# A fixed order of steps, planned with another rehearsal and other ranks

**Profile.** One profiled execution on the slowest core, in us unless ns is written; L12 is line 12 of the kernel. 1 busy time (PEld: TensorE's weight loads), 2 busy tenths in 40 slices (PEclk: granted clock), 3 DMA queues, 4 the chain that ended last, 5 costly groups with the idle time before them and its releaser, 6 DMA issues.

```text
span 388.1 us, 7062 instructions
## 1 busy us (share of the span) xinstructions
PE 354.8 (91%) x2560; PEld 167.8 (43%) x2560; DVE 248.0 (64%) x340; ACT 203.6 (52%) x282; POOL 79.6 (21%) x135
## 2 busy tenths in 40 slices
PE   1999798897998999999999999999988988999984
PEld 0557464554444445443444443334343433434331
DVE  1697897874136565767787776667686767651015
ACT  2454522325665345563465657666657446765841
POOL 4023331202221122122201303031210301114130
PEclk9999999998799999999999999999999969999999
DMA  8500462003112220222110222212030000000002
GB/s 263 210 27 3 125 104 46 5 5 112 19 33 37 44 41 15 38 43 41 25 23 3 36 61 59 42 58 42 29 73 0 6 0 5 2 1 3 2 0 110
DMA packets 11920, 17.36 MB, mean 45 GB/s; under 512 B 2352, under 2 KB 4144, under 8 KB 11888
## 3 DMA queue, kind: packets, MB, share of 16 engines
q1 hardware_dynamic: 10544, 16.26, 17.9%
q10 hardware_dynamic: 1344, 0.66, 0.6%
HBM read 8.26 MB, written 2.36 MB: 27 GB/s over the span
## 4 chain that ended last, share of the span: by engine, by line
PE 82%; DVE 5%; ACT 4%; DMA 3%; issue 3%; SPq 2%; POOL 0%; ACTq 0%; DVEq 0%
PE bank L934 18%; PE bank L896 13%; PE bank L920 13%; PE bank L865 11%; PE bank L951 8%; PE bank L978 7%; PE bank L902 4%; DVE m_neg L767 3%; PE bank L884 2%; PE bank L942 2%; SPq L515 2%; DMA w_qkv<-L_attn_Wv 2%; ACT probs L670 2%; DMA qst<-q_high 1%; PE bank L966 1%
## 5 line engine op out<-in xcount | busy, mean ns | idle before, releaser
L767 DVE TENSOR_REDUCE m_neg<-bank 128x2 f32<-128x1024 f32 (+3 forms) x160 | 176.0, 1117 | 72.6 <-PE bank L902 44.6
L670 ACT ACTIVATE probs<-bank 128x1024 f32<-128x1024 f32 (+2 forms) x160 | 147.5, 939 | 90.2 <-PE bank L920 89.5
L896 PE MATMUL bank<-kst,qst 48*128 48x512 f32 (+3 forms) x384 | 78.1, 415 | 4.6 <-ACT probs L670 1.9
L934 PE MATMUL bank<-probs,v_all 128*32 128x512 f32 (+3 forms) x768 | 80.4, 501 | 0.2
L920 PE MATMUL bank<-qst,kst 50*128 50x512 f32 (+3 forms) x384 | 70.6, 406 | 6.2 <-DVE m_neg L767 4.5
L896 PEld LDWEIGHTS bank<-kst,qst 48*128 48x128 f32 x384 | 37.3, 187 | 63.3 <-issue 58.6
L599 POOL TENSOR_SCALAR_AFFINE_SELECT probs<-probs 128x512 f32<-128x512 f32 x64 | 40.5, 634 | 117.8 <-ACT probs L670 117.6
L920 PEld LDWEIGHTS bank<-qst,kst 50*128 50x128 f32 x384 | 34.5, 188 | 48.3 <-issue 47.3
L865 PE MATMUL bank<-w_qkv,xnT 128*128 128x256 f32 (+1 forms) x128 | 50.4, 520 | 3.2 <-DMA w_qkv<-L_attn_Wv 2.0
L902 PE MATMUL bank<-above,one_of_two 64*128 64x128 bf16 x512 | 36.8, 224 | 0.0
L951 PE MATMUL bank<-w_linT,xnT 128*128 128x512 f32 x64 | 36.7, 660 | 0.0
(11 more groups left out here) (65 smaller groups left out, 220.5 us busy)
## 6 DMA issues: line engine op xcount, KB each, us to landing
x_ring<-L_attn_x SPq DMA_DIRECT2D x16, 256.0 KB, 3.1
qst<-q_high SPq DMA_DIRECT2D x64, 64.0 KB, 2.3
qst<-q_low SPq DMA_DIRECT2D x32, 64.0 KB, 2.3
out<-x_ring SPq DMA_DIRECT2D x8, 256.0 KB, 2.1
w_qkv<-L_attn_Wq SPq DMA_DIRECT2D x1, 1024.0 KB, 7.2
probs<-L_ffn_weight SPq DMA_DIRECT2D x1, 1024.0 KB, 10.6
w_qkv<-L_attn_Wo SPq DMA_DIRECT2D x1, 1024.0 KB, 5.4
qst<-m_home SPq DMA_DIRECT2D x32, 8.0 KB
```

The costliest lines, as they stand in the source:

```text
L670: act.activation(to, pair_view(b, p, w), ACT.Exp, scale=SM_SCALE).then_inc(exp_done, 1)
L767: dve.tensor_reduce(to, pair_view(b, p, keys(s, h)), AX.X, ALU.max, negate=True).then_inc(max_taken, 1)
L896: last = pe.matmul(bank[:, b + r, i * w:(i + 1) * w], qst[rows, buf, q, s % SPAN * P:(s % SPAN + 1) * P], kst[rows, g, h * W:h * W + w], s ...
L934: last = pe.matmul(bank[j * 2 * HD:(j + 1) * 2 * HD, ACC_BANK, W - w:W], v_all[:, g, kt, :], probs[:, r % PROBS, j, W - w:W], start=(kt == ...
```

**Timings so far.**

| | before |
|---|---|
| time, median of 3 runs | 392.95 us (390.15 to 394.98) |
| profiled execution | 389.82 us, span 388.1 us |
| TensorE busy | 354.8 us (91%) |
| VectorE busy | 248.0 us (64%) |
| ScalarE busy | 203.6 us (52%) |
| GpSimd busy | 79.6 us (21%) |
| granted TensorE clock, mean | 0.982 |

**Task.**

```python
xn = _layernorm(x, axis=-1)
q, k, v = xn @ Wq, xn @ Wk, xn @ Wv        # 32, 8 and 8 heads of 16
q, k = _apply_rope(q, cos, sin), _apply_rope(k, cos, sin)
scores = q @ k_h.T / sqrt(16)              # per head, causal
ctx = softmax(scores) @ v_h
s = ctx @ Wo
g = _silu(xn @ ternary_quantize_groupwise(weight).T)   # groups of 128
out = x + s * g
```

**Patch.** Only the planner is changed; the code that issues the instructions is the same. The fixed list of ranks becomes a number for each kind of step. For TensorE the lowest sum wins: the rank, a charge when the step needs another tiling than the last one, a bonus for going on within a group of linear, output or projection, a term that grows with the work that VectorE or ScalarE still has, and a bonus when that work is short. The rehearsal charges a drain and a lead at each change of tiling, and has other durations, hops and landing times. The order in which free units are taken is unchanged.

```diff
-URGENT = 0.9
-HOP = 0.15
-TURNS_FOR = {"PE": ("rows", "back", "q_turn", "k_turn", "value", "x_turn", "project", "max", "score", "w_turn", "linear",
-                    "out", "merge"),
...
+LANDING = {"load": 2.3, "store": 4.2, "fetch": 3.1, "w_fetch": 5.4, "x_again": 3.1, "write": 2.1}
+TILES = {"max": "pairs", "score": "pairs", "value": "columns"}
+LEAD = {"pairs": 0.105, "columns": 0.03, "full": 0.105}
+DRAIN = 0.09
+PE_HOP, HOP = 0.2, 0.06
+TURNS_FOR = {"PE": {"rows": -6.6, "back": 0.05, "q_turn": -1.7, "k_turn": 1.2, "value": -0.2, "x_turn": -18.8,
+            "project": 3, "max": -1.6, "score": 1.3, "w_turn": 14.1, "linear": 1.7, "out": 3.9, "merge": 11.2},
+    "ACT": {"deviation": 4.6, "normalise": -9, "x_out": -3.3, "v_out": -6, "k_split": -2.1, "q_out": 7.5,
+            "k_out": 12.8, "rows": -0.9, "drain": 1.2, "w_out": 2.9, "merge": -4.8, "score": 9.9, "gate": 11.9},
...
+CHANGE, GO_ON, MORE_ROUNDS, AFTER_ROUND, AT_FIRST = 2.1, 3.7, -1.2, -3.6, -17
+SHORT, HURRY, SLOPE = {"max": 2.1, "score": 0.63}, {"max": 4.8, "score": 8.5}, {"max": 1.4, "score": 0.3}
+FED = {"max": "DVE", "score": "ACT"}
+FIRST = ("q_turn", "k_turn", "x_turn", "project")
+
+def pair_time(w):
+    return max(0.111, 0.00045 * w)
...
-            add("PE", "max", (n, s, p, h), (max(0.19, w * 0.00045) + 0.13 * diagonal(s, h)) * both,
+            add("PE", "max", (n, s, p, h), (pair_time(w) + 0.174 * diagonal(s, h)) * both,
...
-            add("PE", "value", (n, kt), w * 0.0017, needs + [("ACT", "drain", n - 1)] * (n >= 1 and kt == 0))
+            add("PE", "value", (n, kt), 2 * max(0.058, w * 0.000835), needs + [("ACT", "drain", n - 1)] * (n >= 1 and kt == 0))
...
-MODE = {"max": "pairs", "score": "pairs", "value": "columns"}
-LANDING = {"load": 2.0, "store": 2.0, "fetch": 3.0, "w_fetch": 4.0, "x_again": 3.0, "write": 2.0}
...
+    def turn(kind, args, takes):
+        key = TURNS_FOR["PE"][kind] + CHANGE * (TILES.get(kind, "full") != tiles)
+        if kind in FED:
+            fed[kind] = [x for x in fed[kind] if x[1] not in known]
+            left = max(0.0, until[FED[kind]] - now) + sum(x[0] for x in fed[kind])
+            key += SLOPE[kind] * left - HURRY[kind] * (left < SHORT[kind])
+        elif kind in ("linear", "out", "project") and not takes:
+            key -= GO_ON
+        elif kind == "value":
+            more = ahead["PE"]["value"][-2:-1]
+            key -= AFTER_ROUND * (last == "value") + MORE_ROUNDS * any(come(x[2]) for x in more)
+        if kind in FIRST and args[0] < SPAN:
+            key += AT_FIRST + FIRST.index(kind)
+        return key
...
-                key = (rank, 0.0)
-                if e == "PE" and kind in ("max", "score"):
-                    to = "DVE" if kind == "max" else "ACT"
-                    mine = left(to, kind)
-                    key = (-1 if mine < URGENT else rank - 0.5 * (kind == "score"), mine)
-                if e == "PE" and kind in FIRST and args[0] < SPAN:
-                    key = (-9 + FIRST.index(kind), 0.0)
-                if e == "PE" and kind in ("linear", "out", "project") and not takes and args not in LAST_PARTS:
-                    key = (-0.5, 0.0)
-                if e == "PE" and kind in ("rows", "back"):
-                    key = (-2, 0.0)
+                key = turn(kind, args, takes) if e == "PE" else rank
...
-                cost += 0.1 * (MODE.get(kind, "full") != mode)
+                ready, split, hop = max([known[f] for f in needs], default=0.0), TILES.get(kind, "full"), PE_HOP
+                if split != tiles:
+                    begin = max(until[e] + DRAIN, now) + LEAD[split]
+                else:
+                    begin = max(until[e], ready + LEAD[split], now + LEAD[split] * (now - until[e] > 1e-6))
+                tiles, last = split, kind
```

More of the change, by code:

```diff
@@ L100, in blocks_needed @@
     return max(need) + 1
-URGENT = 0.9
-HOP = 0.15
 ARRIVALS = {("x", 0): 3.6, ("x", 1): 7.0, ("x", 2): 9.0, ("x", 3): 11.0, ("w", 0): 8.5, ("weight", 0): 14.0}
-TURNS_FOR = {"PE": ("rows", "back", "q_turn", "k_turn", "value", "x_turn", "project", "max", "score", "w_turn", "linear",
-                    "out", "merge"),
[L111 to L116, removed]
+LANDING = {"load": 2.3, "store": 4.2, "fetch": 3.1, "w_fetch": 5.4, "x_again": 3.1, "write": 2.1}
[7 more added lines that the diff above has]
+            "k_out": 12.8, "rows": -0.9, "drain": 1.2, "w_out": 2.9, "merge": -4.8, "score": 9.9, "gate": 11.9},
+    "DVE": {"rotate": -0.3, "k_rest": 5.7, "q_rest": 3.2, "invert": 8.4, "moments": 8, "back": -4.3,
+            "gate": -0.3, "join": 2.6, "finish": 1.8, "add": 3.8, "scales": 8.1, "max": 15.2, "signs": 9.1},
+    "POOL": {"rope_sum": -2.7, "split": -1.6, "mask": 0.6, "quantise": 1.3, "add": 12.6},
+    "SP": {"fetch": 0, "store": 1, "load": 2, "w_fetch": 3, "x_again": 4, "write": 5}}
+CHANGE, GO_ON, MORE_ROUNDS, AFTER_ROUND, AT_FIRST = 2.1, 3.7, -1.2, -3.6, -17
[4 more added lines that the diff above has]
+    return max(0.111, 0.00045 * w)
 def last_score(n):
@@ L136, in all_steps @@
         add("ACT", "normalise", (t,), 0.6, [("DVE", "invert", t)] + [("PE", "x_turn", t - 2)] * (t >= 2))
-        add("PE", "x_turn", (t,), 0.45, [("ACT", "normalise", t)], "misc", [("ACT", "x_out", t)])
+        add("PE", "x_turn", (t,), 0.43, [("ACT", "normalise", t)], "misc", [("ACT", "x_out", t)])
         add("ACT", "x_out", (t,), 0.6, [("PE", "x_turn", t)])
         for i in range(2 * DC):
-            add("PE", "project", (t, i), 0.87 if i < DC else 0.44, [("ACT", "x_out", t), ("w", 0)], None if i else "unit",
+            add("PE", "project", (t, i), 0.854 if i < DC else 0.43, [("ACT", "x_out", t), ("w", 0)], None if i else "unit",
                 [("ACT", "v_out", t)])
@@ L145, in all_steps @@
         add("POOL", "rope_sum", (t,), 1.55, [("DVE", "rotate", t)] + [("PE", "q_turn", t - 2), ("DVE", "k_rest", t - 2)] * (t >= 2))
-        add("PE", "q_turn", (t,), 0.45, [("POOL", "rope_sum", t)], "misc", [("DVE", "q_rest", t)])
+        add("PE", "q_turn", (t,), 0.43, [("POOL", "rope_sum", t)], "misc", [("DVE", "q_rest", t)])
         add("ACT", "k_split", (t,), 0.8, [("POOL", "rope_sum", t)] + [("PE", "k_turn", t - 1)] * (t >= 1))
         add("DVE", "k_rest", (t,), 0.25, [("ACT", "k_split", t)])
-        add("PE", "k_turn", (t,), 0.6, [("DVE", "k_rest", t)], "unit", [("ACT", "k_out", t)])
+        add("PE", "k_turn", (t,), 0.9, [("DVE", "k_rest", t)], "unit", [("ACT", "k_out", t)])
         add("ACT", "q_out", (t,), 0.6, [("PE", "q_turn", t)])
@@ L153, in all_steps @@
         for c in range(DC):
-            add("PE", "linear", (t, c), 0.87, [("ACT", "x_out", t), ("ACT", "w_out", DC - 1)], None if c else "misc",
+            add("PE", "linear", (t, c), 0.854, [("ACT", "x_out", t), ("ACT", "w_out", DC - 1)], None if c else "misc",
                 [("DVE", "gate", t)])
@@ L162, in all_steps @@
         add("POOL", "quantise", (c,), 1.8, [("DVE", "signs", c, NQ - 1)])
-        add("PE", "w_turn", (c,), 0.45, [("POOL", "quantise", c)], "misc", [("ACT", "w_out", c)])
+        add("PE", "w_turn", (c,), 0.43, [("POOL", "quantise", c)], "misc", [("ACT", "w_out", c)])
         add("ACT", "w_out", (c,), 0.6, [("PE", "w_turn", c)])
@@ L179, in all_steps @@
         add("POOL", "split", (n,), 0.6, ([("DVE", "join", n)] if b else [("DVE", "max", *x) for x in mine]) + [("PE", "rows", n - 2)] * (n >= 2))
-        add("PE", "rows", (n,), 0.1, [("POOL", "split", n)], "misc", [("ACT", "rows", n)])
+        add("PE", "rows", (n,), 0.06, [("POOL", "split", n)], "misc", [("ACT", "rows", n)])
         add("ACT", "rows", (n,), 0.28, [("PE", "rows", n)] + [("SP", "store", n - 2)] * (n >= 2))
@@ L188, in all_steps @@
                 both = 1 + (p == 2)
-                add("PE", "score", (n, kt, p), max(0.19, w * 0.00045) * both, [("SP", "store", n)] + used, "unit",
+                add("PE", "score", (n, kt, p), pair_time(w) * both, [("SP", "store", n)] + used, "unit",
                     [("ACT", "score", n, kt, p)])
@@ L194, in all_steps @@
             needs = [("POOL", "mask", n, kt)] if diag else exps
-            add("PE", "value", (n, kt), w * 0.0017, needs + [("ACT", "drain", n - 1)] * (n >= 1 and kt == 0))
+            add("PE", "value", (n, kt), 2 * max(0.058, w * 0.000835), needs + [("ACT", "drain", n - 1)] * (n >= 1 and kt == 0))
         add("ACT", "drain", (n,), 0.6, [("PE", "value", n, last_tile)] + [("PE", "back", n - 2)] * (n >= 2))
-        add("PE", "back", (n,), 0.45, [("ACT", "drain", n)], "misc", [("DVE", "back", n)])
+        add("PE", "back", (n,), 0.43, [("ACT", "drain", n)], "misc", [("DVE", "back", n)])
         add("DVE", "back", (n,), 0.7, [("PE", "back", n)])
@@ L207, in all_steps @@
         misc = "misc" if k < TAIL else None
-        add("PE", "merge", (k,), 0.12 * (hi - lo), [("DVE", "back", blocks_needed(k) - 1)], misc, [("ACT", "merge", k)])
+        copied = [("ACT", "merge", k - 2)] if k >= TAIL + 2 else []
```

(58 more changed lines are left out.)

**Predicted.** TensorE was taken to bound the middle, busy 74.64 of 75.00 us from 205 to 280 us. The terms summed as 393 - 13 - 3 + 2 = 379 us; the stated forecast was 378 us, range 363 to 392.

**After the run.** Change in run time: -6.4%.

The kernel after took 367.60 us (median of 4 runs, 364.13 to 369.14), the kernel before, on the same chip, 392.04 us (390.15 to 394.98). The ratio is 0.9358, with an interval of 0.9261 to 0.9455: 6.4% faster. Some executions of a kernel take over 1.5% longer than its fastest one, mostly at a lower granted clock; medians are over all runs, ratios and their intervals leave these out. The profiled execution took 364.13 us, with a span of 362.4 us and a mean granted clock of 0.998 (before: 388.1 us and 0.982).

A forecast was written before the change was run, and what follows sets the result against it.

The forecast's parts named there:

- the prediction's own price: On TensorE, each change of the array's tiling costs 0.21 us, read from output steps of one and two chunks.
- The term that was to bring most of it: On TensorE from 130 to 375 us, a fifth of about 310 tiling changes disappears, saving 13 us.
- two that were put at 3 us and at nothing: Better supply of TensorE from 280 to 345 us returns perhaps 3 us; the kernel's start hardly moves.
- The change alters only the order, so every duration stays: Across the kernel, step durations stay the same; time can move only through the gaps around the steps.
- A change of tiling costs 0.21 us: In TensorE's output groups, 0.21 us remains once per group, where the array's tiling changes.
- A fifth of the changes gone, 13 us: On TensorE from 130 to 375 us, a fifth of about 310 tiling changes (65 us) goes, saving 13 us.
- Better supply returns perhaps 3 us: From 280 to 345 us TensorE idles 8 us waiting on VectorE's maxima; better supply returns perhaps 3 us.
- the other side: Transfers and evictions later than rehearsed; two more stretches like 280 to 345 us add 16 us: 405 us; slower 0.09.
- The start hardly moves: At the kernel's beginning, the time hardly changes; the same was claimed for the drain.
- New waits take back 2 us: On TensorE's chain, longer groups starve VectorE or ScalarE, and the new waits cost some 2 us.

**Why the prediction was right, and which of its terms were wrong.**

The main cause of the gain is that TensorE stands idle less, and that its clock falls less behind such stands. Of the 25.7 us that the profiled span lost, 13.4 are idle time of TensorE and, by estimate, about 6 its clock. Thirteen changes of tiling fewer make some 2.7 us at the prediction's own price, and the runs don't say what the last 3 to 4 us are. The new order gets there by forming the maxima earlier, so that from 280 to 345 us VectorE has 18.0 us of them to reduce where it had 46.9, and by keeping output chunks for the stretch in which ScalarE's exponentials are the slower work. With these two edits made alone in the kernel before (the old durations kept, 356 changes of tiling against 351) it took 375.5 us: 17 of the 24 us.

- **Direction and range: right, but in part by luck.** Forecast were 378 us (the terms as written add up to 379) and a range of 363 to 392, faster with a chance of 0.68; measured were 367.6 us, 24 us below before where 15 were forecast. The term that was to bring most of it hardly came, and two that were put at 3 us and at nothing brought about 20.
- **"The change alters only the order, so every duration stays": wrong where the clock moves.** A value step of 1.06 us took 1.93 in the kernel before where the granted clock fell to 0.56; of the 12.3 us by which TensorE's busy time fell, about 6 are, by estimate, such steps.
- **A change of tiling costs 0.21 us: this held for the output groups.** One and two output chunks take 1.06 and 1.91 us in the chains of both kernels. The Trainium skill, page "TensorEngine Tiling (Array Packing)", section "Key Properties", says that changing the tiling mode drains TensorE; the 0.21 us that every group bears once, whatever its length, agrees with that.
- **"A fifth of the changes gone, 13 us": the wrong step, and it was the largest term.** I took a charge in the ranks for a fall in the count. Of 351 changes 13 went, some 2.7 us. (The base was too high as well: about 310 changes were put between 130 and 375 us, where the timeline of before has 275.) The charge, 2.1, is one of several terms, and the hurry for VectorE and ScalarE, 4.8 and 8.5, can outweigh it; output chunks still stand alone between pairs. Nor did a real fall help by itself: with the chunks of every linear group joined after planning (293 changes) the two fastest of ten runs took 390.1 and 391.5 us, with more idle time and a lower clock. The runs don't price a change by itself: with the output chunks run as early as they can, and 15 changes fewer, the kernel after was some 5 us slower. No run took the charge alone out of the ranks.
- **"Better supply returns perhaps 3 us" from 280 to 345 us: right mechanism, too small.** The idle time there fell from 7.9 to 0.5 us, and the clock rose from 0.95 to 1.00, which is by estimate 65 x 0.05 = 3.3 us more; together 10.7. The sum took the idle time in that row and not the clock beside it, which the prediction names only for the other side. And the maxima were only part of the waits, 4.2 us of 7.4; the others were for ScalarE's exponentials, which the output chunks now cover.
- **"The start hardly moves": wrong.** From 10 to 130 us TensorE's idle time fell from 8.8 to 3.1 us, and from 90 to 130 us the clock rose from 0.91 to 1.00 (by estimate 40 x 0.09 = 3.6 us): another 9 us. With the maxima made urgent earlier, and nothing else changed in the kernel before, the idle time was 4.8 us there and the clock 1.00, so most of this too comes with earlier maxima.
- **"New waits take back 2 us": none seen.** From 130 to 280 us the idle time is 1.1 us (before 0.7).
- **The other side, 405 us, from a fixed order that misfits the chip:** it didn't come (and 393 with two stretches of 8 us is 409, not 405). In the kernel after the rehearsal fits better than before, not worse: it ends 7 us ahead of the chip's span, where the old one ended 28 us ahead. That a misfit costs is borne out: the new ranks planned with the old durations, which end 23 us ahead, took 379.1 us in place of 367.6. No run made transfers or evictions later.

Both halves of the change are needed. The new ranks on the old rehearsal took 379.1 us, the measured rehearsal under the old ranks 388.5, both together 367.6. What stays open is the last 8 us, between the kernel before with the two edits (375.5 us) and the kernel after. Their profiled spans are 12.1 us apart (the profiled run of the kernel after is its fastest); 6.7 of that are idle time (26.6 and 19.9, most of it between 40 and 280 us) and some 5 busy time. No run parts the tiling's share from the rest of the order there, and none parts TensorE's ranks from the new ranks of VectorE, ScalarE and GpSimd.

**What to carry to other kernels.**

Where engines run fixed lists, read the stretch in which the feeding engine stands, and ask what it could do there. Feed the second engine early enough that its work doesn't pile up at the end, and keep work without urgency for the stretch where the third engine is the limit. The Trainium skill says as much of regimes with different most-contended engines ("Perfetto Trace Analysis", section "Optimization Strategy": performance may be improved by interleaving them), and here eight output chunks moved among the last scores took 4.9 us off (380.4 to 375.5). A charge in a planner's ranks is not a fall in the thing charged: count that in the new order before taking a price times it. And the durations that an order is rehearsed with belong to it: the same ranks took 379.1 us with the old durations and 367.6 with the measured ones.

**What the runs showed of the hardware that I had not expected.**

Short stands can cost twice. In the kernel before, waits of 1.18 and 0.64 us, close together, were followed by a granted clock of 0.75 and 0.56 in the windows from 310 and 315 us, in which a value step took 1.93 us for 1.06. Over its span the clock withheld, by estimate, 7.0 us beside 33.3 us of idle time, and with the linear groups joined 389.8 x 0.044 = 17 us beside 33.2. They don't cost twice each time: with the measured rehearsal under the old ranks, TensorE stood 8.0 us from 280 to 345 us, as long as before, and the clock stayed at 1.00. So the sum of idle time doesn't tell what the clock will do; what does stays open here. The Trainium skill, page "TensorE: Matmul & The Clock Gate", section "What's actually happening", says that the clock follows how busy the array has been, between 1.2 and 2.4 GHz; the windows from 310 us agree. The time of the same fixed order also varies with it, in part: the four runs after took 364.13 and 366.26 us at a mean clock of 0.998 and 1.000, and 368.94 and 369.14 at 0.990 and 0.989.
